# Turning image 1's logits and dispatch weights by VectorE's 32x32 blocks and on-chip DMAs, with new engine orders

## The edit

Image 1's `logitT` and `dispatch` steps leave TensorE. `logit_blocks` transposes 32x32 blocks of the logits on VectorE, sixteen DMAs place them in `turned`, and the column maxima and exponentials read them there. `disp_blocks` and another sixteen DMAs do the same for the exponentials, and the high and low parts of the dispatch weights are made from `turned`. The combine weights of image 1 now land in the place of the logits. There are four turns where there were two, one after another on the same queue and the same two buffers. The steps from image 0's logits on are ordered anew on TensorE, VectorE and ScalarE; image 1's `xnT` and `logit` come before `up(0, 8)`.

```diff
 def comb_target(p):
-    return by_target
+    return by_logits if p else by_target
...
-        TURNS = (("comb", 0), ("comb", 1))
+        TURNS = (("comb", 0), ("logits", 1), ("disp", 1), ("comb", 1))
...
                 for u, (step, p) in enumerate(TURNS):
                     sp.wait_ge(g.blocks_ready, TILES * (u + 1))
-                    if u:
-                        sp.wait_ge(g.comb_lo_ready, 4 * p)
+                    if step == "logits":
+                        sp.wait_ge(g.comb_lo_ready, 4)
+                    elif step == "disp":
+                        sp.wait_ge(g.dispT_ready, IMAGES * ET_TILES)
...
+                def logit_blocks(p, t):
+                    dve.wait_ge((g.logits0_ready, g.logits1_ready)[t], HALVES * (p + 1))
+                    dve.wait_ge(g.turned_got, 16 * SQUARES * SQUARES * turn("logits", p))
+                    dve.transpose(by_source[:, :, :, t].rearrange("p j e a -> p e j a"),
+                                  logits[:, t].rearrange("p (e j a) -> p e j a", j=SQUARES, a=SQUARE)).then_inc(g.blocks_ready, 1)
+
+                def disp_blocks(p, half):
+                    dve.wait_ge(g.dispT_ready, ET_TILES * p + 4 * half + 4)
+                    dve.wait_ge(g.turned_got, 16 * SQUARES * SQUARES * turn("disp", p))
+                    some = slice(4 * half, 4 * half + 4)
+                    dve.transpose(by_source[:, :, some].rearrange("p i e t b -> p (e t) i b"),
+                                  dispT[:, some].rearrange("p e (t i a) -> p (e t) i a", t=TILES, a=SQUARE)).then_inc(g.blocks_ready, 1)
...
                 def col_maxima(p, k):
-                    dve.wait_ge(g.logitsT_ready, 4 * p + k + 1)
+                    if p == 0:
+                        dve.wait_ge(g.logitsT_ready, k + 1)
+                        seen = ring_bank("logitT", p, k)[:].rearrange("p (e n) -> p e n", e=2)
+                    else:
+                        dve.wait_ge(g.turned_got, 16 * SQUARES * SQUARES * (turn("logits", p) + 1))
+                        seen = by_target[:, :, 2 * k:2 * k + 2].rearrange("p i e t b -> p e i (t b)")
...
                 def disp_high(p, n):
-                    act.wait_ge(g.disp_ps_ready, 4 * p + n + 1)
+                    if p:
+                        act.wait_ge(g.turned_got, 16 * SQUARES * SQUARES * (turn("disp", p) + 1))
+                    else:
+                        act.wait_ge(g.disp_ps_ready, n + 1)
```

More of the change, by code:

```diff
@@ L138 @@
     + _of(0, "logitT", 0, 1) + _of(0, "logit", 3) + _of(0, "lastT", 3) + _of(0, "disp", 0) + _of(0, "logitT", 2, 3)
[L139 to L144, removed]
+    + _of(0, "disp", 1) + _of(0, "comb", 0) + _of(0, "up", 0, 1, 2, 3, 4, 5) + _of(1, "pv", 0) + _of(0, "disp", 2, 3)
+    + _of(1, "proj", 0) + _of(0, "up", 6) + _of(1, "xnT", 0) + _of(0, "up", 7) + _of(1, "logit", 0, 1, 2, 3) + _of(1, "z", 0)
+    + _of(0, "up", 8, 9, 10, 11, 12) + _of(1, "z", 1) + _of(0, "up", 13, 14) + _of(1, "z", 2, 3) + _of(0, "up", 15)
+    + _of(1, "up", 0, 1, 2, 3) + _of(0, "out", 0, 1) + _of(1, "up", 4, 5, 6, 7, 8, 9, 10, 11, 12, 13, 14, 15)
+    + _of(1, "out", 0, 1))
 RING_BANKS = 4
@@ L489, in _ @@
                 hidden_low(0, 4)
+                hidden_low(0, 5)
                 prep_rn(1)
-                hidden_low(0, 5)
                 hidden_low(0, 6)
@@ L778, in logit @@
                         .then_inc(g.logits1_ready, 1)
-                def col_maxima(p, k):
-                    dve.wait_ge(g.logitsT_ready, 4 * p + k + 1)
+                def logit_blocks(p, t):
[9 more added lines that the diff above has]
+                                  dispT[:, some].rearrange("p e (t i a) -> p (e t) i a", t=TILES, a=SQUARE)).then_inc(g.blocks_ready, 1)
+                def col_maxima(p, k):
+                    if p == 0:
[4 more added lines that the diff above has]
+                        seen = by_target[:, :, 2 * k:2 * k + 2].rearrange("p i e t b -> p e i (t b)")
                     wait(dve, g.dispT_ready, ET_TILES * (p - 1) + 2 * k + 2)
                     two = slice(2 * k, 2 * k + 2)
-                    dve.tensor_reduce(col_max[:, two], ring_bank("logitT", p, k)[:].rearrange("p (e n) -> p e n", e=2),
-                                      axis=AX_X, op=ALU.max).then_inc(g.col_max_ready, 1)
+                    dve.tensor_reduce(col_max[:, two], seen, axis=mybir.AxisListType.XY if p else AX_X, op=ALU.max)\
+                        .then_inc(g.col_max_ready, 1)
                     dve.wait_ge(g.col_max_ready, 4 * p + k + 1)
@@ L825, in disp_low @@
                     dve.wait_ge(g.disp_hi_ready, 4 * p + n + 1)
-                    low_part(disp_p[1][part], ring_bank("disp", p, n)[:], disp_p[0][part]).then_inc(g.disp_lo_ready, 1)
+                    if p:
+                        high, low = (disp_p[i][part].rearrange("p (e j b) -> p j e b", j=SQUARES, b=SQUARE) for i in range(2))
+                        low_part(low, by_target[:, :, 4 * half:4 * half + 4, t], high).then_inc(g.disp_lo_ready, 1)
+                    else:
+                        low_part(disp_p[1][part], ring_bank("disp", p, n)[:], disp_p[0][part]).then_inc(g.disp_lo_ready, 1)
                 def z_low(p, n):
@@ L939, in _ @@
                 col_reciprocals(0, 0)
+                disp_low(0, 0)
                 softmax(1)
+                z_low(0, 0)
                 col_maxima(0, 3)
-                z_low(0, 0)
-                disp_low(0, 0)
                 disp_low(0, 1)
@@ L947, in _ @@
                 z_low(0, 3)
-                col_reciprocals(0, 1)
-                comb_blocks(0, 0)
                 probabilities(1)
                 comb_low(0, 0)
+                comb_blocks(0, 0)
+                comb_blocks(0, 1)
                 hidden_high(0, 0)
                 hidden_high(0, 1)
-                comb_blocks(0, 1)
                 hidden_high(0, 2)
-                disp_low(0, 2)
-                disp_low(0, 3)
                 hidden_high(0, 3)
                 hidden_high(0, 4)
+                hidden_high(0, 5)
@@ L960, in _ @@
+                disp_low(0, 2)
                 residual(1)
-                hidden_high(0, 5)
                 prep_norm(1)
                 prep_scale(1)
-                hidden_high(0, 6)
+                disp_low(0, 3)
+                prep_normT(1)
+                col_reciprocals(0, 1)
+                comb_low(0, 1)
+                comb_low(0, 2)
+                comb_low(0, 3)
+                logit(1, 0)
+                hidden_high(0, 6)
+                logit_blocks(1, 0)
+                logit(1, 1)
@@ L965, in _ @@
+                logit_blocks(1, 1)
+                z_low(1, 0)
+                row_maxima(1, 0)
+                w2_low()
                 hidden_high(0, 7)
-                comb_low(0, 1)
                 hidden_high(0, 8)
-                prep_normT(1)
-                comb_low(0, 2)
                 hidden_high(0, 9)
-                w2_low()
-                comb_low(0, 3)
                 hidden_high(0, 10)
-                logit(1, 0)
-                row_maxima(1, 0)
                 hidden_high(0, 11)
-                logit(1, 1)
@@ L978, in _ @@
                 col_maxima(1, 0)
                 col_maxima(1, 1)
+                col_maxima(1, 2)
+                col_maxima(1, 3)
+                disp_blocks(1, 0)
+                disp_blocks(1, 1)
+                hidden_high(0, 12)
+                hidden_high(0, 13)
                 row_maxima(1, 1)
[L981 to L984, removed]
                 z_low(1, 1)
-                hidden_high(0, 13)
+                col_reciprocals(1, 0)
@@ L987, in _ @@
+                hidden_high(0, 14)
+                hidden_high(0, 15)
+                z_low(1, 2)
                 row_reciprocals(0)
+                z_low(1, 3)
+                disp_low(1, 0)
+                disp_low(1, 1)
                 comb_blocks(1, 0)
                 comb_blocks(1, 1)
[L990 to L996, removed]
@@ L997, in _ @@
-                disp_low(1, 2)
                 g_low(0, 0)
                 hidden_high(1, 0)
-                disp_low(1, 3)
+                hidden_high(1, 1)
                 g_low(0, 1)
                 g_low(0, 2)
-                hidden_high(1, 1)
+                disp_low(1, 2)
                 g_low(0, 3)
-                hidden_high(1, 2)
-                comb_low(1, 0)
-                col_reciprocals(1, 1)
+                disp_low(1, 3)
                 finish(0, 0)
                 finish(0, 1)
+                hidden_high(1, 2)
@@ L1010, in _ @@
                 hidden_high(1, 3)
+                comb_low(1, 0)
+                hidden_high(1, 4)
+                comb_low(1, 1)
+                comb_low(1, 2)
+                col_reciprocals(1, 1)
+                hidden_high(1, 5)
                 row_reciprocals(1)
-                hidden_high(1, 4)
-                hidden_high(1, 5)
-                comb_low(1, 1)
                 hidden_high(1, 6)
@@ L1017, in _ @@
                 hidden_high(1, 8)
```

(107 more changed lines are left out.)

## The program it belongs to

```python
x = x + _L0_conv_ref(_ln_c(x), ...)             # deformable attention, 4 windows of 8x8 per image
t = _to_tokens(x)                               # (16, 256, 256)
t = t + _L0_ffn_ref(_ln_t(t), ...)

def _L0_ffn_ref(x, gamma_x, gamma_slot, slot_embeds, w1, w2):
    xn = rms_norm(x, gamma_x)
    se = rms_norm(slot_embeds, gamma_slot)      # (8, 128, 256)
    logits = jnp.einsum('bsd,etd->bset', xn, se)
    dispatch = jax.nn.softmax(logits, axis=1)   # over the tokens s
    slots = jnp.einsum('bsd,bset->betd', xn, dispatch)
    h = jax.nn.gelu(slots @ w1, approximate=False)
    processed = h @ w2
    combine = jax.nn.softmax(logits.reshape(b, s, e * t), axis=-1)
    return jnp.einsum('bnd,bsn->bsd', processed.reshape(b, e * t, d), combine)
```

## Where the time went without the edit

| | before |
|---|---|
| time, median of 3 runs | 188.2 us (187.78 to 188.8) |
| profiled execution, its own time | 189.12 us |
| its span, slowest of 8 cores | 187.3 us (the cores: 185.7 to 187.3) |
| PE busy | 178.9 us (96%), 1122 matmuls |
| PEld / DVE / ACT / POOL busy | 145.7 / 105.3 / 95.7 / 76.4 us |
| granted TensorE clock | 0.991 on core 0, 1.000 on the others |
| chain that ended last | PE 84%, POOL 3%, DMA 3%, issue 3%, ACT 3% |

### One profiled run, no edit

How to read it: one execution, slowest core, us unless ns; L and a number is a source line. 1 busy time by engine, 2 the same in 40 slices (tenths; PEclk the granted TensorE clock), 3 DMA queues, 4 the chain that set the end, 5 groups by cost and what they waited for, 6 DMA issues and landing times.

```text
span 187.3 us, 3055 instructions; the slowest of 8 cores (185.7 to 187.3 us)
## 1 busy us (share of the span) xinstructions
PE 178.9 (96%) x1122; PEld 145.7 (78%) x1122; DVE 105.3 (56%) x216; ACT 95.7 (51%) x188; POOL 76.4 (41%) x75
## 2 busy tenths in 40 slices
PE   6588999998999999999999999999999999999994
PEld 5446345445688879898988989898989998998993
DVE  1759886648768891585664388444810543422351
ACT  3159897779638974367042749737420253112320
POOL 2354139981930026366373005231700776362500
PEclk9879999999999999999999999999999999999999
DMA  5997000000034002310000000233000000000001
GB/s 117 219 322 264 0 5 2 0 3 0 0 84 143 0 0 56 83 35 0 2 0 3 2 0 0 61 82 84 0 32 0 28 0 3 0 0 0 3 0 56
DMA packets 5886, 7.92 MB, mean 42 GB/s; under 512 B 1008, under 2 KB 4720, under 8 KB 5872
## 3 DMA queue, kind: packets, MB, share of 16 engines
q1 hardware_dynamic: 5872, 7.73, 14.8%
HBM read 5.37 MB, written 0.52 MB: 31 GB/s over the span
## 4 chain that ended last, share of the span: by engine, by line
PE 84%; POOL 3%; DMA 3%; issue 3%; ACT 3%; DVE 1%; SPq 0%; DVEq 0%; POOLq 0%
PE bank L1389 39%; PE banks L1389 28%; DMA small_operands<-small 3%; PE banks L1534 3%; POOL logits L442 2%; PE bank L1631 2%; PE bank L1621 2%; PE bank L1548 2%; PE banks L1517 2%; ACT h L1106 1%; PE bank L1438 1%; ACT L1092 1%; PE bank L1586 1%; PE banks L1427 1%; POOL se_rn L432 1%
## 5 line engine op out<-in xcount | busy, mean ns | idle before, releaser
L396 POOL TENSOR_TENSOR hidden_lo<-h_f,hidden_hi 128x512 fp32r<-128x512 f32 x32 | 46.2, 1448 | 74.7 <-DVE hidden_hi L854 74.7
L1206 ACT ACTIVATE h_f<-bank,col_rec 128x512 f32<-128x512 f32 x32 | 21.9, 687 | 45.1 <-PE bank L1389 23.6
L1389 PE MATMUL banks<-comb_hi,hidden_hi 128*128 128x256 f32 x128 | 36.6, 286 | 0.0
L1389 PE MATMUL banks<-comb_lo,hidden_hi 128*128 128x256 f32 x128 | 36.2, 282 | 0.0
L1389 PE MATMUL banks<-comb_hi,hidden_lo 128*128 128x256 f32 x128 | 36.1, 282 | 0.0
L854 DVE CAST hidden_hi<-h_f 128x512 fp32r<-128x512 f32 x32 | 18.7, 588 | 26.1 <-ACT h_f L1206 14.0
L1389 PE MATMUL bank<-z_hi,disp_hi 128*128 128x512 f32 x64 | 26.0, 407 | 0.0
L1389 PE MATMUL bank<-z_lo,disp_hi 128*128 128x512 f32 x64 | 25.2, 394 | 0.0
L1389 PE MATMUL bank<-z_hi,disp_lo 128*128 128x512 f32 x64 | 25.2, 394 | 0.0
L1389 PEld LDWEIGHTS banks<-comb_hi,hidden_hi 128*128 128x128 f32 x128 | 24.4, 191 | 0.7 <-issue 0.4
L1389 PEld LDWEIGHTS banks<-comb_hi,hidden_lo 128*128 128x128 f32 x128 | 24.4, 191 | 0.3
(11 more groups left out here) (194 smaller groups left out, 359.8 us busy)
## 6 DMA issues: line engine op xcount, KB each, us to landing
w_in<-w SPq DMA_DIRECT2D x2, 1024.0 KB, 9.6
logits<-slot_embeds SPq DMA_DIRECT2D x1, 1024.0 KB, 10.4
turned<-blocks SPq DMA_DIRECT2D x16, 64.0 KB, 2.0
turned<-blocks SPq DMA_DIRECT2D x16, 48.0 KB, 2.0
small_operands<-small SPq DMA_DIRECT2D x1, 539.5 KB, 8.0
small_operands<-small SPq DMA_DIRECT2D x1, 521.5 KB, 8.0
xs<-x SPq DMA_DIRECT2D x2, 256.0 KB, 4.0
out<-xs SPq DMA_DIRECT2D x4, 128.0 KB, 1.7
```

What stands on the lines that cost most here:

```text
L396: pool.tensor_tensor(lo, h_f[:, i % 2], hi.bitcast(F32), ALU.subtract).then_inc(g.h_lo_ready, 1)
L1206: act.activation(h_f[:, i % 2], ring_bank("up", p, i)[:], ACT.Gelu, scale=col_rec[:, p, i // 2:i // 2 + 1])\
L1389: last = pe.matmul(ps, stationary[u], moving[v], start=first and i == 0 and j == 0, stop=final and i == len(steps) - 1 and j == len(TERMS) ...
```

## On the chip

Faster: a run takes 0.77% less time than it did.

| | before | after |
|---|---|---|
| time, median of 19 runs each | 188.89 us (187.76 to 192.93) | 187.32 us (186.41 to 189.87) |
| ratio | | 0.9923 (95%: 0.9903 to 0.9943) |
| profiled span, slowest core | 187.3 us | 186.1 us (the cores: 183.4 to 186.1) |
| PE busy | 178.9 us, 1122 matmuls | 176.2 us, 1090 matmuls |
| DVE / ACT / POOL busy | 105.3 / 95.7 / 76.4 us | 111.4 / 98.3 / 73.3 us |

What follows compares the result with a forecast made beforehand. TensorE was taken to bound the kernel: 3.3 - 1.0 - 0.5 - 1.2 - 0.4 = 0.2 us in hand, likeliest gain put at 1.0 us since waits may in part not arise. Forecast 187.2 us, range 185.2 to 190.0.

Steps and rivals of the forecast that it cites:

- the four places named: TensorE waits forecast for the earlier `xnT` (1 us), z (0.5), before `up(1, 0)` (1.2) and the combine turn (0.4).
- Bound by TensorE, 3.3 us removed: TensorE bounds the kernel where the change acts; 32 transposes of image 1 at 0.103 us each are worth 3.3 us.
- The series of turns: Image 1's logits, dispatch and combine weights turn in a row off TensorE, about 12.6 us each; dispatch low parts at 127.0.
- The forecast's way to a slower kernel: VectorE holds casts behind maxima and block transposes; turns start 1 to 2 us late, stalls 5 to 6 us: 190.5 us; slower 0.25.
- A wait of 1.2 us for the dispatch weights before image 1's first up product: At `up(1, 0)`: TensorE arrives at 125.8 and waits about 1.2 us for low parts ready at 127.0.
- A wait of 0.5 us in z: In image 1's z steps on TensorE: perhaps another 0.5 us of waiting.
- 1 us for the earlier `xnT`: At image 1's `xnT` transposes, moved earlier: perhaps 1 us of TensorE waiting for VectorE's normalisation.
- 0.4 us for the combine turn: Image 1's combine weights, turned only after the dispatch weights, land at 142 and may cost another 0.4 us.
- The 0.8 us that the forecast put on top of its sum: The sum left 0.2 us in hand; the likeliest gain was put at 1.0 us since waits may in part not arise.

## Afterwards

### Why the prediction was right, and which of its steps missed

**The main cause.** In the kernel before, TensorE is busy for 127.99 of the 128 us from 50 to 178, so taking 32 transposes from it is worth their full time, about 3.2 us. The kernel gained only 1.5 us (ratio 0.9923; 1.7 us in the stretch from image 0's first logits to the last down projection). Most of the rest went into one new wait of 1.25 us on TensorE, at the end of a chain that the turn of image 1's logits by VectorE and DMAs starts. Two runs show both halves. With 24 of the 32 transposes simply left out of the kernel before, that stretch fell by 2.5 us on the two cores that kept the full clock, 0.104 us each. With 32 idle transposes added to the changed kernel it rose by only 1.9 us to 129.1 us, and the time was that of the kernel before (ratio 0.9994), since they filled the wait of 1.25 us.

**How near the number came was in part luck.** 187.2 us was forecast and 187.32 measured, but the forecast took a gain of 1.0 us off 188.2 us, the median of three runs, and the kernel before has a median of 188.89 over 19 and gained 1.5 us. The two differences nearly cancel. The mechanism (work removed, less new waits) held, and the waits came at three of the four places named; the sizes of the waits did not, as follows.

**Bound by TensorE, 3.3 us removed: right.** Twelve transposes between 120.17 and 121.40 us gave 0.103 us each; the runs gave 2.5 us for 24 and 3.15 us for 32.

**The series of turns: right in its order, the turns too long.** The forecast had the logits' turn land at 106.0, the dispatch turn at 125.1 and the low parts ready at 127.0 us; they came at 105.5, 123.7 and 125.7 us, in a trace whose stretch begins 0.5 us later, so 1.0, 1.9 and 1.8 us sooner than forecast. The term that was mis-sized is the turn, from the end of the block transposes to the landing: 12.6 us was taken for each (11.19 for the issues less 0.59 for the last, plus 2.0; the 2.35 us of block transposes are not in it), the logits' took 12.3 and the dispatch weights' 11.5 us, which is 1.4 of the 1.8 us. The 11.19 us came from a turn in which one issue lasted 1.77 us where the median was 0.59. The sixteen issues are what is long; the last landing takes 2.0 us. VectorE transposes in 32x32 blocks (the Trainium skill, "VectorE: DVE Perf Modes", section "The three transpose paths": a 4x4 grid of blocks transposed each for itself, not one 128x128 transpose), and it is because of that grid that this kernel needs sixteen DMAs; the trace agrees, with sixteen issues per turn. The forecast's way to a slower kernel, turns that start 1 to 2 us late because VectorE is busy, did not come: before the last block transpose of the dispatch weights VectorE sat idle for 0.57 us, waiting for ScalarE's exponentials.

**A wait of 1.2 us for the dispatch weights before image 1's first up product: wrong.** They were ready 0.44 us before TensorE came. TensorE came when it was forecast (126.19, so 125.7 on the clock of the trace before, against 125.8); it was the weights that came 1.8 us sooner.

**A wait of 0.5 us in z, the product of xn and w1: right place, too small.** The last of its four parts, `hidden_in(1, 3)`, waited 1.25 us for a low part, `z_low(1, 1)`, that VectorE makes. The estimate left out that the row maxima (1.2 us) and two casts, which took 2.10 us where two in a row elsewhere take 0.77, stand ahead of it on VectorE. **1 us for the earlier `xnT`, the transposes of image 1's normalised tokens: too large**, it was 0.23 us (0.59 instead of 0.36 us for its four transposes). **0.4 us for the combine turn: nearly**, the first combine product of image 1, `gather(1, 0)`, was 0.23 us late. In sum 3.15 to 3.3 less 1.25, 0.23 and 0.23 leaves 1.4 to 1.6 us, against 1.7 measured in the stretch. The waits were forecast at 3.1 us and came to 1.7: 2.1 us too much in three of them, 0.75 too little in z. The 0.8 us that the forecast put on top of its sum, for waits that might not arise, covered part of the remaining 1.4.

**Two other orders did not take the wait away.** With `z_low(1, 1)` moved ahead of the row maxima on VectorE, `gather(0, 7)` waited 1.6 us for the low part of a GELU in its place, and the stretch was 127.7 us instead of 127.2. With two GELUs also ahead of the combine exponentials, TensorE was 1.6 us sooner at image 1's first up product and waited 2.05 us there for the dispatch weights (189.5 us, ratio 1.0028). From image 1's logits to its dispatch weights lie two turns in a row, and TensorE has just enough other work to cover them: with the logits 5.5 us later the kernel took 193.35 us (ratio 1.0234). So the earlier logits are what makes the change possible. Whether a shorter turn, with its sixteen issues divided between two queues, would remove the wait was not tried. Whether the new orders alone would cost or bring something with real transposes stayed open: that kernel took 206.9 us, from waits of its own.

### What to carry to other kernels

Work taken from the engine that never idles was worth its face value here wherever the clock stayed full; what replaces it has to be laid out as a chain in time, and compared with the other work that engine has in hand until the result is needed. Here, from the end of image 1's logits (90.73 us) to its dispatch weights (125.75), 35.0 us of chain stood against 34.2 us of other work (126.19 - 90.73 - 1.25), so moving one wait only uncovered the next. To judge a change below 1%, measure a stretch between two fixed instructions on every core: it agreed to 0.1 us over eight cores before and after, where the spans after differed by 2.7 us.

### What the runs showed of the hardware that was not expected

- A wait of TensorE of 1.9 to 2.3 us cost more than itself on some cores and not on others: behind the wait for the dispatch weights the granted clock fell to 0.66 to 0.71 in the 5 us from 125 us on in four cores and stayed at 1.00 in the other four. After a wait of 3.95 us it was 0.61 and then 0.50 in the next two windows of 5 us, and matmuls of 512 columns started 0.43 us apart instead of 0.23.
- The clock also dipped where TensorE was busy throughout (0.81 in one window of 10 us, core 4 of the kernel with 24 transposes left out); 1.6 us of its 2.5 us gain were lost on two cores, 0.5 us on four.
- Of two turns of equal size one took 12.3 and one 11.5 us; in the slower one a single DMA issue lasted 1.38 us instead of 0.59. No run shows why.
